# Three softmax attentions: score products contract over 125 and 128 rows, padded with cleared rows

**Profiler page.** One profiled execution on the slowest core, in us unless ns is written; L12 is line 12 of the kernel. 1 busy time (PEld: TensorE's weight loads), 2 busy tenths in 40 slices (PEclk: granted clock), 3 DMA queues, 4 the chain that ended last, 5 costly groups with the idle time before them and its releaser, 6 DMA issues. The chain is left out here.

```text
span 1298.1 us, 15329 instructions; the slowest of 8 cores (1272.1 to 1298.1 us)
## 1 busy us (share of the span) xinstructions
PE 1033.7 (80%) x4992; PEld 497.9 (38%) x4992; DVE 812.4 (63%) x2068; ACT 498.2 (38%) x724; POOL 305.4 (24%) x208
## 2 busy tenths in 40 slices
PE   3847557677767779988958999799994899976978
PEld 2212223222525343444622333466661334332336
DVE  4899898988577563624548886422236789455514
ACT  3835133322310433433321567543432356631343
POOL 0077488888000631410050000000002000020000
PEclk9868789989757989777866899899995689985558
DMA  2345437663400100001063110000024210001000
GB/s 79 105 144 153 140 131 210 194 198 126 161 1 1 36 1 0 1 1 46 17 205 84 39 38 2 9 1 1 1 104 132 49 35 5 2 1 50 2 1 5
DMA packets 26543, 81.46 MB, mean 63 GB/s; under 512 B 5705, under 2 KB 11337, under 8 KB 25625
## 3 DMA queue, kind: packets, MB, share of 16 engines
q1 hardware_dynamic: 25937, 80.15, 20.1%
q10 hardware_dynamic: 528, 0.34, 0.1%
HBM read 74.58 MB, written 3.93 MB: 60 GB/s over the span
## 5 line engine op out<-in xcount | busy, mean ns | idle before, releaser
L684 DVE TENSOR_TENSOR_SCAN scratch<-psum,scratch 128x1024 f32<-128x1024 f32 x64 | 144.9, 2280 | 3.1 <-POOL scratch L605 2.3
L550 ACT ACTIVATE psum<-weights,small 128x1024 f32<-128x1024 f32 x64 | 71.4, 1118 | 164.5 <-DVE scratch L684 164.5
L1440 ACT ACTIVATE scratch<-psum 128x1024 f32<-128x1024 f32 (+1 forms) x96 | 88.4, 953 | 95.9 <-PE psum L1397 63.7
L2343 DVE SCALAR_TENSOR_TENSOR x_stream<-psum,expert_weights,x_stream 128x128 f32<-128x128 f32 x192 | 54.1, 344 | 103.8 <-PE psum L2255 92.4
L427 PE MATMUL psum<-products,constants 128*128 128x512 f32 x176 | 98.5, 692 | 19.5 <-DVE products L692 19.4
L2255 PEld LDWEIGHTS psum<-weights,scratch 128*128 128x128 f32 x832 | 104.4, 200 | 22.1 <-issue 16.6
L2255 PE MATMUL psum<-weights,scratch 128*128 128x128 f32 x832 | 108.3, 286 | 1.6 <-DVE expert_weights L2176 0.5
L1466 DVE TENSOR_REDUCE small<-psum 128x1 f32<-128x512 f32 x128 | 84.8, 686 | 18.9 <-PE psum L1376 17.7
L2300 ACT ACTIVATE scratch<-psum,weights 128x512 f32<-128x512 f32 x80 | 55.0, 687 | 94.5 <-PE psum L2240 94.5
L1376 PE MATMUL psum<-weights 72*128 72x512 bf16 (+3 forms) x192 | 65.8, 397 | 31.8 <-PEq L68 14.0
L2240 PE MATMUL psum<-scratch,weights 128*128 128x512 f32 (+1 forms) x192 | 78.5, 559 | 4.1 <-ACTq L2286 2.5
(11 more groups left out here) (382 smaller groups left out, 1912.3 us busy)
## 6 DMA issues: line engine op xcount, KB each, us to landing
normed<-bc_rows SPq DMA_DIRECT2D x43, 512.0 KB, 5.3
normed_again<-bc_rows SPq DMA_DIRECT2D x31, 512.0 KB, 5.3
normed_t<-bc_rows SPq DMA_DIRECT2D x10, 512.0 KB, 6.4
weights<-in_retention SPq DMA_DIRECT2D x1, 5066.5 KB, 16.8
weights<-in_wide_experts SPq DMA_DIRECT2D x1, 4193.0 KB, 17.1
weights<-in_gated_layer SPq DMA_DIRECT2D x1, 3868.5 KB, 12.3
weights<-k_parts SPq DMA_DIRECT2D x24, 96.0 KB
weights<-q_parts SPq DMA_DIRECT2D x24, 96.0 KB
```

Of the source, the lines that this page charges most:

```text
L550: nc.scalar.activation(decay[m % 2], delta[b][:, k, :], ACT.Exp, scale=neg_a[:, k, n:n + 1]).then_inc(s_dec, 1)
L684: nc.vector.tensor_tensor_scan(state[:, m % DEPTH, :], decay[m % 2], inp[:, m % DEPTH, :], 0.0, ALU.mult, ALU.add).then_inc(s_st, 1)
L1440: nc.scalar.activation(room_of(n, t)[:, 2 * pair:2 * pair + 2, 0:w], c.psum[:, first:first + 2, 0:w], ACT.Exp, scale=SCORE_SCALE).then_inc ...
L2343: ins = nc.vector.scalar_tensor_tensor(out=d, in0=bank[:, t * P:(t + 1) * P], scalar=c.cw_flat[:, bass.ds(g * TG * NE + t * NE + e, 1)], i ...
```

**Timings so far.**

| | us |
|---|---|
| median of 3 runs | 1305.31 |
| lowest, highest | 1296.24, 1306.95 |
| span of the profiled execution (slowest core, 3) | 1298.1 |
| spans of the eight cores | 1272.1 to 1298.1 |
| mean granted clock of TensorE, core 3 | 0.825 |
| PE busy | 1033.7 (80%) |
| DVE busy | 812.4 (63%) |
| ACT busy | 498.2 (38%) |
| POOL busy | 305.4 (24%) |
| first and last row product of the first two attentions | 677.8, 1117.8 |

**Task.**

```python
# L2: by pages
pages = jnp.arange(T) // PAGE_SIZE
allowed = pages[None, :] <= pages[:, None]
scores = jnp.einsum('bqhd,bkhd->bhqk', q, k) * scale
scores = jnp.where(allowed[None, None], scores, jnp.finfo(scores.dtype).min)
attn = jax.nn.softmax(scores, axis=-1)
out = jnp.einsum('bhqk,bkhd->bqhd', attn, v).reshape(B, T, E)
...
# L3 attention: causal
scores = jnp.einsum('bhqd,bhkd->bhqk', Q, K) / math.sqrt(d_k)
scores = jnp.where(causal, scores, -jnp.inf)
probs = jax.nn.softmax(scores, axis=-1)
attn = jnp.einsum('bhqk,bhkv->bhqv', probs, V)
...
# last layer: causal, 16 query heads on 4 key heads
k = jnp.repeat(k, rep, axis=2)
v = jnp.repeat(v, rep, axis=2)
scores = jnp.einsum('bthd,bshd->bhts', q, k) / np.sqrt(HD)
scores = jnp.where(causal[None, None], scores, -jnp.inf)
attn = jax.nn.softmax(scores, axis=-1)
```

**Change tried.** The nine products' rows stay where they are (0 to 71), page masks too (72 to 103). The three rows of maxima and ones move to rows 125 to 127, and all rows between hold zeros: row products read rows 0 to 124, key products all 128. GpSimd writes the zeros, from row 64 up, ahead of the loads: into the first operand room in the norm ahead of either of the first two attentions, into the other two rooms at the start of the attention, into the last attention's keys in the norm ahead of it and into its queries in the stage that makes them. The loads wait for the clears.

```diff
--- before.py
+++ after.py
@@ -83,7 +83,7 @@
...
 
-def norm_stage(c, name, src, dst, dst_t, rms=False, eps=LN_EPS, gain=None, bias=None, load=None, NT=NT, router=None, residual=None):
+def norm_stage(c, name, src, dst, dst_t, rms=False, eps=LN_EPS, gain=None, bias=None, load=None, NT=NT, router=None, residual=None, cleared=None):
 
@@ -100,6 +100,8 @@
...
         def _(pool):
+            if cleared is not None:
+                nc.gpsimd.memset(cleared[ZERO_FROM:P, :], 0.0)
             if residual is not None:
@@ -188,24 +190,29 @@
...
 
-def twice_normed_stage(c, name, src, once, twice, twice_t, eps_again, gain=None, bias=None, load=None, arrived=None):
+def twice_normed_stage(c, name, src, once, twice, twice_t, eps_again, gain=None, bias=None, load=None, arrived=None, cleared=None):
 
...
     by_act = [t for t in range(NT) if t % TG == TG - 1]
-    with c.stage(name, "dve var_ready std_ready var_again_ready std_again_ready scale_ready shift_ready tile_normed tile_normed_act transposed copied once_done") as (block, sems):
-        s_dve, s_var, s_std, s_var2, s_std2, s_rs, s_sh, s_tile, s_tile_a, s_tr, s_cp, s_once = sems
+    with c.stage(name, "dve var_ready std_ready var_again_ready std_again_ready scale_ready shift_ready tile_normed tile_normed_act transposed copied once_done room_cleared") as (block, sems):
+        s_dve, s_var, s_std, s_var2, s_std2, s_rs, s_sh, s_tile, s_tile_a, s_tr, s_cp, s_once, s_clr = sems
 
...
             c.clear(sp)
+            if cleared is not None:
+                sp.wait_ge(s_clr, 1)
             if load is not None:
...
         def _(pool):
+            if cleared is not None:
+                nc.gpsimd.memset(cleared[ZERO_FROM:P, :], 0.0).then_inc(s_clr, 1)
+                pool.wait_ge(s_clr, 1)
             if once is not None:
@@ -915,7 +922,8 @@
...
 PROD_ROWS = PARTS * PARTS * HD_
-ROWS = PROD_ROWS + PARTS
+MAX_ROW = P - PARTS
+ZERO_FROM = 64
 BUFS = 3
@@ -1229,9 +1237,9 @@
...
 
-    def __init__(self, c, q_buf, k_buf, ones, pages):
+    def __init__(self, c, room, q_buf, k_buf, ones, pages):
+        self.room = room
         self.c, self.q_buf, self.k_buf, self.ones, self.pages = c, q_buf, k_buf, ones, pages
-        self.max_row = PROD_ROWS if pages is None else PROD_ROWS + PAGES
         self.once = 16 if pages is None else 16 + 16 * 4
@@ -1246,7 +1254,7 @@
...
 
-        eng.dma_start(self.k_buf[n][self.max_row:self.max_row + PARTS, :].rearrange("p (a b) -> p a b", b=P),
+        eng.dma_start(self.k_buf[n][MAX_ROW:P, :].rearrange("p (a b) -> p a b", b=P),
                       self.ones.unsqueeze(1).to_broadcast([PARTS, HG * NTB, P])).then_inc(self.c.loaded[2 * n], 16)
@@ -1262,6 +1270,14 @@
...
         self.load(eng, 0, 1)
+
+    def zero_rows(self, eng, cleared):
+
+        for half in range(2):
+            eng.wait_ge(self.c.half_stored[half], self.c.half_stores[half])
+        for n in range(1, BUFS):
+            self.c.nc.gpsimd.memset(self.room[n][ZERO_FROM:P, :], 0.0).then_inc(cleared, 1)
+            eng.wait_ge(cleared, n)
 
@@ -1289,7 +1305,7 @@
...
     max_rows = [small_bf[0:PARTS * N, P * (i + 1):P * (i + 2)] for i in range(2)]
-    q_buf, k_buf, MAX_ROW, ROWS = ops.q_buf, ops.k_buf, ops.max_row, ops.max_row + PARTS
+    q_buf, k_buf = ops.q_buf, ops.k_buf
     order = attention_order()
@@ -1299,9 +1315,9 @@
...
     names = ("key_scores row_scores max_ready exp_ready values_added half_copied sums_turned normalised "
-             "maxima_split maxima_turned maxima_copied rows_set_even rows_set_odd values_ready recip_ready mask_ready dve")
+             "maxima_split maxima_turned maxima_copied rows_set_even rows_set_odd values_ready recip_ready mask_ready rows_cleared dve")
     with c.stage(name, names) as (block, sems):
-        s_ks, s_rs, s_max, s_exp, s_pv, s_half, s_turn, s_norm, s_split, s_mt, s_mc, *s_rows, s_v, s_rec, s_mask, s_dve = sems
+        s_ks, s_rs, s_max, s_exp, s_pv, s_half, s_turn, s_norm, s_split, s_mt, s_mc, *s_rows, s_v, s_rec, s_mask, s_zero, s_dve = sems
 
@@ -1319,6 +1335,7 @@
...
             ops.second_half(sp)
+            sp.wait_ge(s_zero, 1)
             ops.load(sp, 1, 0)
@@ -1327,6 +1344,7 @@
...
                     ops.load(sp, 1, 1)
+                    sp.wait_ge(s_zero, BUFS - 1)
                     ops.constant_rows(sp)
@@ -1344,6 +1362,8 @@
...
             nc.gpsimd.tensor_copy(wide_mask[:, GRP - P:GRP], mask).then_inc(s_mask, 1)
+            pool.wait_ge(s_mask, 2)
+            ops.zero_rows(pool, s_zero)
             for g in range(NGROUPS):
@@ -1373,8 +1393,8 @@
...
                 keys = lo // GRP * HG * GRP + h * GRP
-                nc.tensor.matmul(c.bank(bank)[:, 0:hi - lo], q_buf[g % BUFS][0:PROD_ROWS, at:at + P],
-                                 k_buf[g % BUFS][0:PROD_ROWS, keys:keys + hi - lo], start=True, stop=True).then_inc(s_rs, 1)
+                nc.tensor.matmul(c.bank(bank)[:, 0:hi - lo], q_buf[g % BUFS][0:MAX_ROW, at:at + P],
+                                 k_buf[g % BUFS][0:MAX_ROW, keys:keys + hi - lo], start=True, stop=True).then_inc(s_rs, 1)
 
@@ -1394,8 +1414,8 @@
...
                     at = half * HG * GRP + (h + 1) * GRP - w
-                    ins = nc.tensor.matmul(c.bank(KEY_BANK + 2 * (unit % 2) + m)[:, 0:w], k_buf[g % BUFS][0:ROWS, keys:keys + P],
-                                           q_buf[g % BUFS][0:ROWS, at:at + w], start=True, stop=True)
+                    ins = nc.tensor.matmul(c.bank(KEY_BANK + 2 * (unit % 2) + m)[:, 0:w], k_buf[g % BUFS][:, keys:keys + P],
+                                           q_buf[g % BUFS][:, at:at + w], start=True, stop=True)
                     if key_mask is not None and on_diagonal(n, t):
@@ -1596,6 +1616,8 @@
...
             nc.gpsimd.memset(v_all[:, :, :, HD_:HD_ + 1], 1.0).then_inc(s_clr, 1)
+            pool.wait_ge(s_clr, 2)
+            nc.gpsimd.memset(q_buf[ZERO_FROM:P, :].bitcast(F32), 0.0).then_inc(s_clr, 1)
 
@@ -1620,6 +1642,7 @@
...
             act.wait_ge(c.own_stored[1], OWN_STORES)
+            act.wait_ge(s_clr, 3)
             load_own_queries(act, [0], c.dram_own_q, q_buf, c.own_loaded[0])
@@ -1692,7 +1715,7 @@
...
     keys = k_buf.rearrange("p (b g t) -> p b g t", b=SHARE, g=NGROUPS)
-    key_tile = lambda g, j: keys[0:ROWS, j // 2, g, j % 2 * P:(j % 2 + 1) * P]
+    key_tile = lambda g, j: keys[:, j // 2, g, j % 2 * P:(j % 2 + 1) * P]
     names = "row_scores max_ready key_scores exp_ready values_added sums_copied sums_turned normalised maxima_split maxima_turned maxima_copied rows_set_even rows_set_odd dve"
@@ -1711,7 +1734,7 @@
...
                 for part in range(PARTS):
-                    dst = queries[PROD_ROWS + part:PROD_ROWS + part + 1, g, :, :].rearrange("p h (i t) -> p (h i) t", t=P)
+                    dst = queries[MAX_ROW + part:MAX_ROW + part + 1, g, :, :].rearrange("p h (i t) -> p (h i) t", t=P)
                     sp.dma_start(dst, max_rows[g % 2][part * N:(part + 1) * N, :]).then_inc(s_rows[g % 2], 16)
@@ -1725,7 +1748,7 @@
...
                     pe.wait_ge(s_max, n - 1)
-                nc.tensor.matmul(c.bank(ROW_BANK + n % 2), queries[0:PROD_ROWS, g, h, i * P:(i + 1) * P], keys[0:PROD_ROWS, lo // QUARTER:(lo + GRP) // QUARTER, g, :],
+                nc.tensor.matmul(c.bank(ROW_BANK + n % 2), queries[0:MAX_ROW, g, h, i * P:(i + 1) * P], keys[0:MAX_ROW, lo // QUARTER:(lo + GRP) // QUARTER, g, :],
                                  start=True, stop=True).then_inc(s_rs, 1)
@@ -1744,7 +1767,7 @@
...
                 for x, bank in enumerate(banks):
-                    nc.tensor.matmul(bank[:, :, 0:w_], key_tile(g, j), queries[0:ROWS, g, 2 * x:2 * x + 2, OWN - w_:OWN],
+                    nc.tensor.matmul(bank[:, :, 0:w_], key_tile(g, j), queries[:, g, 2 * x:2 * x + 2, OWN - w_:OWN],
                                      start=True, stop=True)
@@ -2557,7 +2580,7 @@
...
         pages = [c.spare[0:PAGES, i * SEQ // 2:(i + 1) * SEQ // 2].bitcast(BF16) for i in range(2)] if by_page else None
-        ops = Operands(c, [x[:, 0:HG * SEQ // 2].bitcast(BF16) for x in operand], [x[:, HG * SEQ // 2:].bitcast(BF16) for x in operand],
+        ops = Operands(c, operand, [x[:, 0:HG * SEQ // 2].bitcast(BF16) for x in operand], [x[:, HG * SEQ // 2:].bitcast(BF16) for x in operand],
                        c.ones_bf, pages)
@@ -2607,7 +2630,8 @@
...
     w = c.weights(4)
-    norm_stage(c, "n4", c.x, c.a, c.ht, load=arrival(c, 4, c.load_weights(5)))
+    first_operand = c.regions[0][:, REGIONS[0] - HG * SEQ:]
+    norm_stage(c, "n4", c.x, c.a, c.ht, load=arrival(c, 4, c.load_weights(5)), cleared=first_operand)
 
@@ -2621,7 +2645,7 @@
...
     w = c.weights(6)
-    norm_stage(c, "n6", c.x, c.a, c.ht, load=arrival(c, 6, c.load_weights(7)))
+    norm_stage(c, "n6", c.x, c.a, c.ht, load=arrival(c, 6, c.load_weights(7)), cleared=first_operand)
 
@@ -2634,10 +2658,10 @@
...
         arrival(c, 7)(sp)
-        sp.dma_start(k_buf[PROD_ROWS:ROWS, :].rearrange("p (a b) -> p a b", b=P),
```

(4 more changed lines are left out.)

**Predicted.** The prediction took TensorE at 1.2 GHz to set the pace in the attentions' slow windows. Gains of 6, 10 and 5 us made 21, taken as 17; with 1 us added for clears it forecast 1289 us, range 1268 to 1308.

**Outcome.** Change in run time: -2.7%.

The changed kernel takes 1267.6 us (median of 4 runs, 1263.9 to 1278.1) against 1306.1 us before (4 runs). The ratio of the two is 0.9727, with a 95% interval of 0.9655 to 0.9798: 26 to 45 us less. In some executions the cores of one die show a lower granted clock and take longer, as in one of the four before (1335.6 us); the ratios, and the times given with the experiments, leave these out. TensorE's busy time falls from 1033.7 to 979.0 us, with the same 4992 products; VectorE's stays (812.4 and 813.5 us).

The account below looks back on a forecast made before the run.

Parts of the forecast that it names:

- No product gets cheaper: All products: none loses or gains columns, so no TensorE time is removed directly; only a sooner clock rise can pay.
- The clock answers to the rows contracted: Row-score products: low use of the array's rows plausibly causes 1.2 GHz, as TensorE was busy 94% of a window.
- The last attention, forecast at 5 us: Last attention: VectorE at 9.65 of 10 us while rows alone run, so only keys and values gain, about 5 us.
- The first two, forecast at 6 and 10 us: First and second attention: a risen clock brings back VectorE's deficit in the slow windows, 6 and 10 us.
- The deficit of VectorE in the slow windows: About 2 us in 10 for some 30 us of the first attention, 2 to 4 for some 40 of the second.
- such gaps: Gaps between row products, which may keep part of the slow clock; for them 21 us was taken as 17.
- The clears, forecast at 1 us on the path: GpSimd clears, about 4.5 us for 4096 floats and 2.2 for 2048, mostly in slack; 1 us reaches the path.
- The rival: Clock answers to 32-column value products or gaps: nothing won, clears leave 1308 us; no chance of its own given.

**Why the prediction was right in its mechanism and too small in its size.**

**The main cause.** TensorE stood at 1.2 GHz where it was fully busy, and padding the contraction of score products from 72 and 75 rows to 125 and 128 let it go to 2.4 GHz. In the last attention the time at 1.2 GHz fell from all of 76 us (on seven of the eight cores; 69 of 74 on the other) to 21 to 27 of 59.5 us, and that attention alone gave 16.6 us; the second gave 7.3 and the first 3.2 us. With all clears and waits kept but products over 72, 75 and 107 rows, the last attention was again 76.2 us, all at 1.2 GHz, and the first two took 146.0 and 152.7 us. So about 25 of the 27 us are the rows' doing; the other 2 lie in the second attention, whose median ranged from 152.7 to 155.9 us over the kernels that do not pad it.

**No product gets cheaper.** The prediction said that the change takes no TensorE work away and can pay only through the clock. Right: there are 4992 products in both, a row product of 512 columns at 1.2 GHz took 608 ns with 72 rows and 608 ns with 125, and the weight load took 104 ns with 72 rows and 102 ns with 125. The Trainium skill, on its page "TensorE: Matmul & The Clock Gate", section "LDWEIGHTS (loading the stationary operand)", says that this time depends on columns and not on the contraction; the trace agrees. The weight loads of the row products, before (L1376) and after (L1396):

```profile
L1376 PEld LDWEIGHTS psum<-weights 72*128 72x128 bf16 x192 | 18.0, 104 | 85.2 <-DVE small L1472 29.8
L1396 PEld LDWEIGHTS psum<-weights 125*128 125x128 bf16 x192 | 17.7, 102 | 86.3 <-DMA weights<-q_parts 31.1
```

**The clock answers to the rows contracted.** The prediction had this as a plausible cause, read from row products at 1.2 GHz with TensorE busy in 94% of a window of 10 us. The cause holds, but that reading of it does not: the window (690 to 700 us) holds 12 row products and 16 key and value products, so it says nothing of row products by themselves. Where row products do run alone, the first 15.4 us of the last attention, with TensorE busy 7.68 of 10 us, 125 rows left the clock at 1.2 GHz just as 72 did. It is in the mixed stretch behind them that the rows count, and there either kind is enough: with key products alone at 128 rows that attention took 59.7 us, with row products alone at 128 rows 61.9 us.

**The last attention, forecast at 5 us, gave 16.6.** This is the step that failed. The prediction looked at one window of 10 us, row products alone with VectorE busy 9.65, took the stretch with row products to be VectorE's, and let only keys and values gain. The page had more to say: three slices in a row with a clock digit of 5, and TensorE's digits there at 6, 9 and 7. From 20 us to 60 us of the stage TensorE was busy 40.00 of 40 us at half clock, with VectorE at about 22. Before, on core 3:

```profile
core 3: us, PE busy (x) PEld busy (x) DVE busy (x) ACT busy (x) POOL busy (x), PEclk, DMA share, GB/s
1199.00:1211.00 12.00, 12.00 (x92) 4.76 (x90) 7.12 (x20) 3.65 (x7) 0.00 (x0) 0.50 0.00 1
1211.00:1229.00 18.00, 18.00 (x116) 6.92 (x115) 10.84 (x31) 5.59 (x9) 0.00 (x0) 0.50 0.01 1
1229.00:1239.00 10.00, 10.00 (x73) 3.98 (x71) 3.87 (x13) 4.55 (x6) 0.00 (x0) 0.50 0.01 2
```

A TensorE at 100% and 1.2 GHz is the bound, and doubling its clock can give back up to half of those 40 us, an estimate; 16.6 came. With 2.4 GHz no engine is busy throughout (TensorE 15.11, VectorE 11.86, ScalarE 9.10 of 18 us). What sets the pace there is not shown.

**The first two, forecast at 6 and 10 us, gave 3.2 and 7.3.** The deficit of VectorE in the slow windows was taken as won in full. In the first attention 27 to 32 us at 1.2 GHz remain of 36 to 40, in the second 28 to 29 of 41 to 63. The opening of each stays slow for 18 to 22 us (row products alone for the first 15 to 17), and so does a second dip of 6 to 11 us from about 32 us on. The forecast of 21 us in all was cut to 17 for such gaps. A cut was right for these two, which gave 10.5 of the 16 us, and wrong for the last.

**The clears, forecast at 1 us on the path.** They cost about 2 us ahead of either of the first two attentions. From the last product of the layer ahead to the first row product, the median core took 32.8 and 27.4 us before, 34.6 and 29.6 in the change, and 34.7 and 29.7 with the clears and waits but no padding. Ahead of the last attention it is under 1 us. Why a clear of 3.5 us in the norm costs 2 us is not shown. The kernel with the clears but no padding was at 1.0038 (0.9987 to 1.0089) of the one before, which holds 4 us as well as none.

**The sum.** The forecast was 17 us less for the clock and 1 more for the clears, 1289 us; 1267.6 us was measured, just under the low end of the range. Of the 38 us between the medians about 25 are shown to come from the change: the three attentions gave 27 us and the stages between them grew by about 3, and the median core of the profiled executions went from 1282.8 to 1257.8 us. A second series agrees: with key products alone padded, where each attention is within 0.5 us of the change's, the kernel took 1268.8 us against 1293.2 us (1284.3 to 1303.3) for the kernel before, 24.4 us less. The other 13 or so are not shown to come from the change. In the profiled executions 13.6 us of 36.0 lie ahead of the first attention, where the slowest core of before ran at a clock of 0.81 or less. A smaller part may be the second attention, which varied by 9 us among cores before (150.7 to 159.8) and varies by 2 now (146.7 to 148.4), since a metric of the slowest core gains by that as well. So the forecast was 9 us short of what the change is shown to do. The rest of the miss goes with a kernel before that measured 13 us more here than in the second series.

**The rival.** The prediction feared that value products of 32 columns, which stay, hold the clock down. In the last attention they don't: they run unchanged in the same stretch at 2.4 GHz. In the second attention, from which that fear was read, the dip in which they run at 1.2 GHz is shorter (on the slowest cores 10 us, where it was 24) but not gone.

**What stays open.** Why, without padding, the second attention held 2.4 GHz for its last 96 us (TensorE busy 93.5 of them) while the last one did not hold it. When 16 products that nobody reads were put ahead of its first key product, still without padding, its clock rose and fell back 14 us later. Before, on core 3:

```profile
core 3: us, PE busy (x) PEld busy (x) DVE busy (x) ACT busy (x) POOL busy (x), PEclk, DMA share, GB/s
1047.00:1143.00 96.00, 93.49 (x741) 38.02 (x738) 65.19 (x227) 63.38 (x87) 0.40 (x1) 1.00 0.05 14
```

Both mix 72-row, 75-row and value products. Their proportions differ, and no run here varied them. On one of the eight cores of before the clock even rose in the last attention without padding, 69 us into it. Nor did any run vary the number of rows between 75 and 125, so how few rows would do is not known.

**What to carry to other kernels.**

Look for stretches in which TensorE is busy throughout and its granted clock is 0.50: that is a bound that may be lifted without taking any work away. If the products there contract over little more than half of the rows, zero rows in the operands are worth a try. Here they cost no time in the products and 3.5 us of GpSimd for 64 x 4096 floats, of which about 2 us reached the path, and they doubled the clock of most of the last attention. Padding one kind of product in the mixture may be enough. Judge a stage by all of its windows, not by its first: in the window of the last attention that the prediction took VectorE was busy 9.65 of 10 us, in the 40 us behind the opening TensorE was busy 40.00.

**What the runs showed of the hardware.**

Busy time alone did not release the clock. In the last attention forty microseconds with TensorE busy 40.00 stayed at 1.2 GHz with 72 and 75 rows, and the same stretch with zeros to 125 and 128 rows ran at 2.4 GHz, less busy (10.85 of 12 and 15.11 of 18 us). The Trainium skill, page "TensorE: Matmul & The Clock Gate", section "What's actually happening", has activity release the throttle, set by how busy TensorE has been recently. The traces agree that what the engine does counts, since 16 unread products over 128 rows raised the clock of the unpadded kernel here. They show besides that, in this mixture of products, more rows raised the clock where more busy time did not, and that rows of zeros count as rows.

A clock once raised is not kept either. 14 us after that rise, with 72 and 75 rows and TensorE busy 10.32 of 12 us, it was back at 1.2 GHz, and it stayed there while TensorE was busy 17.75 of 18 us.
